# Gate and up projections by Strassen's seven products, and one down projection over all 44 hidden tiles, on 8 cores

## The chip, the cores and the metric

The program runs on 8 NeuronCores of one Trainium2 chip. Each core has its own engines: TensorE (PE, with its weight loads as PEld), VectorE (DVE), ScalarE (ACT), GpSimd (POOL), and SyncE (SP), which only issues DMAs here. The metric is the device time in microseconds of the slowest core; smaller is better. Two cores share one sequence of the batch. Cores with an even number ("even cores") have the role `ROLES[0]`, odd cores have `ROLES[1]`; the two roles differ in shapes and in memory maps.

## The reference

One layer of a transformer over a batch of 4 sequences of 2048 rows, width D = 2048, in float32:

- `x = x + attention(layernorm(x))`, 16 heads of 128, causal, with biases on Q, K, V and the output projection;
- `x = x + down(silu(gate(ln)) * up(ln))` with `ln = layernorm(x)`; gate and up are 2048 -> 5632, down is 5632 -> 2048. Their weights come as int32 values 0 to 255 and stand for `(wq - 128) * scale`, one scale for each output row.

The change touches only the second line.

## The kernel before, in words

**Split.** An even core owns the first 9 row tiles of its sequence (1152 rows), an odd core the last 7 (896 rows), and no core sends anything to another. Everything up to the output projection is as it was in both kernels: layer norm, the attention stage with heads taken one after the other, the output projection (`pe_o`, L875 in the profile), then transposes of the normalized rows (`pe_transpose_tile`, L736), which give `m.at`, the layer's input with the 2048 channels on the partitions in 16 chunks.

**Gate and up.** The 5632 hidden units are 44 tiles of 128, taken in 22 slices of 2 (`NSL`). For each slice the gate weights and then the up weights (4096 bf16 per partition, converted from int32 by the DMA; `load_gu`, issued on POOL at L386) are shifted by -128 on DVE (`dve_convert_gu`, L553). `pe_gu` (L900) then makes, for each of the 2 tiles and each part of the rows (3 parts of 384 on even cores, 2 of 448 on odd ones), one product: 16 matmuls, one for each chunk of 128 channels, accumulated in one PSUM bank. ACT turns a gate product into `silu(scale * gate)` (L727), and DVE multiplies an up product by its scale and that (`dve_a`, L578), which gives a piece of the hidden product `m.a` in bf16. Two banks serve gate, two serve up.

**Down.** There is no room for all 44 tiles of `m.a`, so the tiles are cut into groups (`gt`: six groups on even cores, four on odd ones). After each group, PE runs `pe_d` (L913) over the tiles of the group for all row tiles and all four blocks of 512 output columns, 8 to 12 matmuls each, and DVE adds each result to the residual `m.xa`, which is kept in SBUF in float32 (`dve_d`, L589). The down weights are shifted and also multiplied by their scale on DVE (`dve_convert_wd`, L560 and L564).

**What sets the order.** Each engine runs a list of instructions written out by hand, in program order, with a semaphore wait ahead of each. POOL's list (`pool_share`) holds the weight loads of this stage and, before it, four additions of the output bias to the residual (`add_bo`, L400). SP's list ends with the stores of the result, one for each 128x512 block, issued as soon as `dve_d` of the last group has made it.

## Time and profile before

| | |
|---|---|
| runs shown | 1779.95, 1784.36, 2121.18 us; median 1784.36 |
| span of the profiled execution, slowest core (core 5) | 1780.8 us |
| spans of the even cores | 1757.6 to 1763.3 us |
| spans of the odd cores | 1775.6 to 1780.8 us |
| busy on core 5: PE, DVE, ACT, POOL | 1718.1 (96%), 814.3 (46%), 416.5 (23%), 95.3 (5%) |
| core 5, gate and up matmuls (L900) | 534.8 us busy |
| core 5, down matmuls (L913) | 266.6 us busy |
| core 0, gate and up matmuls (L900) | 688.9 us busy |

The span runs from the first to the last instruction of a core. No other time of the profiled execution is listed: the median of the runs is 3.6 us above its span, and that is taken for what lies around the span. "Busy" of PE counts the union of its matmuls, which are pipelined, so the mean duration of one matmul is longer than the pace at which they follow each other; the pace is the busy time of a group divided by its count. In a row of the groups the last part is the time in which the engine stood idle just before these instructions, and what released it. The granted clock is TensorE's, as a share of 2.4 GHz.

### The profile page before, as it was taken

What the parts mean: (1) busy time and instruction counts of PE and PEld (TensorE: products, weight loads), DVE (VectorE), ACT (ScalarE), POOL (GpSimd) and SP (SyncE); (2) the same over time, 40 slices, a digit from 0 to 9 for tenths busy, and PEclk for the clock granted to TensorE, in tenths of its full rate; (3) what the DMA queues carried; (4) which work ended last, traced back from release to release, by engine and by line L of the source; (5) the groups of instructions that cost most, each with busy time, mean ns of one, the idle gap of its engine ahead of it and who ended that gap; (6) DMA issues with size and microseconds to landing.
All of it is one profiled execution on the core that took longest, in us unless ns stands there. A gap on an engine that the chain in (4) does not pass through costs nothing.

```text
span 1780.8 us, 25081 instructions; the slowest of 8 cores (1757.6 to 1780.8 us)
## 1 busy us (share of the span) xinstructions
PE 1718.1 (96%) x9840; PEld 883.7 (50%) x9840; DVE 814.3 (46%) x1035; ACT 416.5 (23%) x577; POOL 95.3 (5%) x122
## 2 busy tenths in 40 slices
PE   3999999999999999999798999999999999999999
PEld 1545555555555555555344555445554555445544
DVE  4735555555555555566556243223323343224333
ACT  1543444433433333344203111000110011000000
POOL 0000000000000000000240000000000000000000
PEclk9999999999999999999899999999999999999999
DMA  9633111131013111223676444235444654245413
GB/s 227 205 66 64 25 25 24 25 72 24 14 23 60 25 25 24 51 46 89 179 146 119 72 91 78 57 78 104 91 72 93 120 95 79 52 78 111 85 44 122
DMA packets 27529, 137.09 MB, mean 77 GB/s; under 512 B 3600, under 2 KB 3600, under 8 KB 17168
## 3 DMA queue, kind: packets, MB, share of 16 engines
q0 software_dynamic: 16416, 103.82, 31.7%
q1 hardware_dynamic: 10992, 31.60, 5.1%
q8 instruction: 84, 1.38, 0.3%
q14 instruction: 37, 0.30, 0.1%
HBM read 231.87 MB, written 7.34 MB: 134 GB/s over the span
## 4 chain that ended last, share of the span: by engine, by line
PE 90%; DVE 3%; issue 3%; DMA 2%; ACT 1%; DVEq 0%; POOL 0%; ACTq 0%; SPq 0%; POOLq 0%
PE PS L900 30%; PE PS L782 28%; PE PS L913 15%; PE PS L858 4%; PE PS L824 4%; PE PS L841 4%; PE PS L875 3%; DVE SM L500 2%; DMA AR<-wvp 1%; DMA AR<-x 1%; PE PS L736 1%; ACT AR L681 1%; PE PS L799 1%; ACT AR L660 0%; PE PS L826 0%
## 5 line engine op out<-in xcount | busy, mean ns | idle before, releaser
L782 PE MATMUL PS<-AR 128*128 128x512 bf16 (+1 forms) x2560 | 577.9, 375 | 7.6 <-ACT AR L660 7.6
L900 PE MATMUL PS<-AR 128*128 128x448 bf16 x2816 | 534.8, 353 | 0.8 <-ACT AR L727 0.8
L900 PEld LDWEIGHTS PS<-AR 128*128 128x128 bf16 x2816 | 275.7, 98 | 258.8 <-issue 2.5
L782 PEld LDWEIGHTS PS<-AR 128*128 128x128 bf16 x2560 | 242.0, 98 | 255.4 <-issue 12.1
L913 PE MATMUL PS<-AR 128*128 128x512 bf16 x1232 | 266.6, 379 | 1.3 <-DVE AR L578 1.3
L681 ACT ACTIVATE AR<-PS,SM 128x2048 bf16<-128x2048 f32 (+6 forms) x112 | 184.5, 1648 | 313.0 <-DVE SM L500 313.0
L500 DVE TENSOR_REDUCE SM<-PS 128x1 f32<-128x2048 f32 (+6 forms) x112 | 211.6, 1890 | 91.5 <-PE PS L826 88.0
L727 ACT ACTIVATE AR<-PS,SGP 128x448 f32<-128x448 f32 x88 | 55.7, 634 | 666.1 <-PE PS L900 666.1
L528 DVE COPY AR<-PS 128x1024 bf16<-128x1024 bf16 x224 | 132.1, 590 | 160.8 <-PE PS L841 160.2
L913 PEld LDWEIGHTS PS<-AR 128*128 128x128 bf16 x1232 | 120.5, 98 | 146.7 <-issue 1.7
L578 DVE SCALAR_TENSOR_TENSOR AR<-PS,SUP,AR 128x448 bf16<-128x448 f32 x88 | 60.2, 684 | 273.3 <-PE PS L900 273.3
L589 DVE TENSOR_TENSOR AR<-AR,PS 128x512 f32<-128x512 f32 x112 | 77.0, 688 | 222.9 <-PE PS L913 222.9
L841 PEld LDWEIGHTS PS<-IDT,AR 128*128 128x128 bf16 x1456 | 100.1, 98 | 63.1 <-issue 15.9
L841 PE MATMUL PS<-IDT,AR 128*128 128x128 bf16 x1456 | 118.6, 220 | 11.9 <-DVE AR L528 11.8
L824 PE MATMUL PS<-AR 128*128 128x512 bf16 (+3 forms) x400 | 97.7, 362 | 6.7 <-ACT AR L681 5.0
L858 PE MATMUL PS<-AR 128*128 128x512 bf16 (+1 forms) x448 | 84.8, 341 | 0.3
L512 DVE TENSOR_SCALAR AR<-AR,SM 128x2048 bf16<-128x2048 bf16 (+6 forms) x112 | 78.1, 697 | 12.0
L875 PE MATMUL PS<-AR 128*128 128x512 bf16 x350 | 76.4, 379 | 1.1 <-ACT AR L689 1.1
L553 DVE TENSOR_SCALAR AR<-AR 128x4096 bf16<-128x4096 bf16 x44 | 54.5, 1240 | 44.6 <-DMA AR<-wgp 34.0
L858 PEld LDWEIGHTS PS<-AR 128*128 128x128 bf16 x448 | 42.7, 98 | 37.5 <-issue 1.8
L674 ACT ACTIVATE AR<-PS 128x512 bf16<-128x512 f32 x64 | 38.1, 595 | 78.4 <-PE PS L782 78.4
L736 PE MATMUL PS<-IDT,AR 128*128 128x128 bf16 x368 | 26.6, 228 | 29.6 <-DVE AR L493 19.9
(44 smaller groups left out, 638.8 us busy)
## 6 DMA issues: line engine op xcount, KB each, us to landing
AR<-wgp POOLq DMA_DIRECT2D x22, 1024.0 KB, 8.0
AR<-wup POOLq DMA_DIRECT2D x22, 1024.0 KB, 8.2
AR<-x SPq DMA_DIRECT2D x16, 1024.0 KB, 8.0
AR<-wdp POOLq DMA_DIRECT2D x8, 1536.0 KB, 10.0
AR<-wdp POOLq DMA_DIRECT2D x8, 1280.0 KB, 9.6
AR<-wvp POOLq DMA_DIRECT2D x16, 512.0 KB, 9.0
AR<-wkp POOLq DMA_DIRECT2D x16, 512.0 KB, 5.2
AR<-wqp POOLq DMA_DIRECT2D x16, 512.0 KB, 5.3
```

The lines of the kernel that those rows point to most:

```text
L500: v.reduce_max(neg_max(k, i), psf[:, c0:c0 + r.width(j)], axis=AX.X, negate=True).then_inc(s_mx, 1)
L512: v.tensor_scalar_mul(p, p, row_rcp(k, i)).then_inc(s_sc, 1)
L528: v.tensor_copy(dst, src).then_inc(p_ev, 1)
L589: v.tensor_tensor(x_sl, x_sl, bank(4 + n % 4), ALU.add).then_inc(d_ev, 1)
L681: a.activation(m.pb[k % 2][:, c0:c0 + w], psf[:, c0:c0 + w], AF.Exp, bias=neg_max(k, i), scale=1.0, accum_out=row_sum(k, i)).then_inc(s_ex, 1)
L782: mm = t.matmul(out, lhs, rhs, start=(c == 0), stop=(c == NCH - 1))
L824: t.matmul(psf[:, a0:a1], q, m.kb[h % 2][:, a0 - c0:a1 - c0], start=True, stop=a1 < c1)
L841: mm = t.transpose(bank16(4)[:, col * 128:(col + 1) * 128], m.pb[k % 2][:, c0 + kt * 128:c0 + (kt + 1) * 128], IDT.ap())
L858: mm = t.matmul(bank(5)[:, q0:gw], m.vt[h // 4 % 2][:, v0:v0 + 128], m.pt[g][:, kt * gw + q0:(kt + 1) * gw], start=(kt == 0), stop=(kt == ...
L875: mm = t.matmul(bank(o_bank(n)), m.at[:, c0:c0 + 128], m.wo[dm][:, c * 512:(c + 1) * 512], start=(c == c1), stop=(c == NCH - 1))
L900: mm = t.matmul(bank(2 * up + p % 2)[:, 0:r.qw], w[:, w0:w0 + 128], m.at[:, c0:c0 + r.qw], start=(c == 0), stop=(c == NCH - 1))
L913: mm = t.matmul(bank(4 + n % 4), m.a[k][:, tt * 128:(tt + 1) * 128], m.wd[dm][:, k * 512:(k + 1) * 512], start=(k == 0), stop=(k == nk - 1))
```

## The change

**Seven products.** Slice 0 stays as it was, in plain products (`pe_plain`), with row parts of 288 (even) or 448 (odd). For the other 21 slices, gate and up are two sets s = 2 to 43 of weights, and each set is a 2x2 block matrix: 2 hidden tiles by 2 halves of the channels (8 chunks each), A11, A12, A21, A22. The rows are halved too: B11, B12, B21, B22 are a half of the channels by a part of `hw` rows (`hw` = 288 on even cores, which then need `ni` = 2 passes for each set; 448 and `ni` = 1 on odd ones). `pe_pass` makes seven products of 8 matmuls each in place of eight: M1 = (A11+A22)(B11+B22), M3 = A11(B12-B22), M4 = A22(B21-B11), M6 = (A21-A11)(B11+B12), M7 = (A12-A22)(B21+B22), M5 = (A11+A12)B22, M2 = (A21+A22)B11, each into the next of 8 PSUM banks in turn (`pe_ring_wait`: a product waits for the result of the product eight before it to be read).

**Sums.** The five sums of rows are made once, on DVE, on 8 chunks at a time. For each set DVE makes five sums of weight blocks of 1024 elements per partition: s1 in `dve_sum_wa` (behind a shift of half the weights), s5 and s2 in `dve_sum_wb`, two differences in `dve_diff_wb`; ACT shifts the other half (`act_shift_wb`). The four quadrants of the result are put together in SBUF in float32: ACT copies M3 and M4; DVE adds M1 to M3 ("T"); POOL adds M4 ("z"); DVE makes C22 by adding M6 ("F"), adds M7 ("E"), makes C12 by adding M5 and C21 by adding M2; POOL subtracts C12 from C11 ("sub0") and C21 from C22 ("sub1"). For gate sets ACT then runs two Silu over 576 or 896 elements, in place; for up sets DVE runs two multiplications of that width into `m.a` ("a0" and "a1", a1 in the next pass).

**Down, residual and queues.** All 44 tiles of `m.a` are kept, in the space of the residual among others. The residual is stored to a buffer in HBM, row tile by row tile, during the output projection's last block, and read back in 128x512 blocks at the end. One down projection follows over 44 tiles; its weights are shifted only, in three parts for each block of columns, and DVE multiplies each PSUM result by the scale and then adds it to the residual block. POOL's list now holds the weight loads and z, sub0 and sub1.

The diff, cut to its core. Only added lines and those around them are shown, and eight leading blanks of each line are left off.

```diff
+ ni=2, hw=288, dparts=[0, 12, 28, 44]),
...
+    gh=[f32(101376 + i * 4608, 4608) for i in range(2)], uc=[f32(110592, 4608)],
...
+    gh=[f32(78848, 7168)], uc=[f32(86016, 7168), f32(161280, 7168)],
...
+def pass_buf(r, m, n):
+    s, i = r.pass_of(n)
+    return m.gh[i] if s % 2 == 0 else m.uc[((s - 3) // 2 * r.ni + i) % len(m.uc)]
...
+def muls_before(r, m, n, row):
+    s, i = r.pass_of(n)
+    u = (s // 2 - 2) * r.ni + i if s % 2 == 0 else (s - 3) // 2 * r.ni + i - len(m.uc)
+    return r.nq + 2 * u + row + 1 if u >= 0 else r.nq
...
+    s.wait_ge(x1s, 16 * r.no)
+    s.wait_ge(a_mu, r.nq + 2 * (NSL - 1) * r.ni)
+    load_sd(s, m, 0)
+    load_sd(s, m, 1)
+    for n in range(nx):
+        load_x1(s, r, m, n)
     for n in range(nd):
         dm, tt = n // r.no, n % r.no
+        s.wait_ge(d_ev, n + 1)
         s.dma_start(out=y_out.ap()[tt * 128:(tt + 1) * 128, dm * 512:(dm + 1) * 512],
+                    in_=m.xs[n % nx]).then_inc(yst[n % nx], 16)
+        if n >= 2 and n - 2 + nx < nd:
+            s.wait_ge(yst[(n - 2) % nx], 16 * ((n - 2) // nx + 1))
+            load_x1(s, r, m, n - 2 + nx)
...
+def load_wa(g, m, s):
+    c0 = s // 2 * 4096
+    w_in = wg_in if s % 2 == 0 else wu_in
+    g.dma_start(out=m.ws[s % 2].raw[:, 0:2048], in_=w_in.ap()[:, c0:c0 + 2048]).then_inc(wal[s % 2], 16)
...
+def pool_z(g, r, m, n):
+    buf = pass_buf(r, m, n)
+    g.wait_ge(t_ev, n + 1)
+    g.wait_ge(m4_ev, n + 1)
+    x = quad(r, buf, 0, 0)
+    g.tensor_tensor(x, x, quad(r, buf, 1, 0), ALU.add).then_inc(z_ev, 1)
+def pool_sub(g, r, m, n, row):
+    buf = pass_buf(r, m, n)
+    if row == 0:
+        g.wait_ge(e_ev, n + 1)
+        g.wait_ge(c12_ev, n + 1)
+        x = quad(r, buf, 0, 0)
+        g.tensor_tensor(x, x, quad(r, buf, 0, 1), ALU.subtract).then_inc(c_sb, 1)
+    else:
+        g.wait_ge(f_ev, n + 1)
+        g.wait_ge(c21_ev, n + 1)
+        x = quad(r, buf, 1, 1)
+        g.tensor_tensor(x, x, quad(r, buf, 1, 0), ALU.subtract).then_inc(c_sb, 1)
...
     for dm in (0, 2, 3):
         add_bo(g, r, m, dm)
+    g.wait_ge(o_mm, 4 * r.no)
+    if r.first:
+        g.wait_ge(bo_ad, 4)
+        load_wd(g, r, m, 0, 0)
+    else:
+        load_wa(g, m, 1)
+        load_wb(g, m, 1)
+    g.wait_ge(g_mm, r.nq)
+    load_wa(g, m, 2)
+    load_wb(g, m, 2)
+    g.wait_ge(u_mm, r.nq)
+    load_wa(g, m, 3)
+    load_wb(g, m, 3)
+    for n in range(r.np):
+        s, i = r.pass_of(n)
+        if i == r.ni - 1 and s + 2 < 2 * NSL:
+            g.wait_ge(wb_rd, 4 * (s - 1))
+            g.wait_ge(m_mm, 7 * n + 3)
+            load_wa(g, m, s + 2)
+            g.wait_ge(m_mm, 7 * n + 5)
+            load_wb(g, m, s + 2)
+        if n == r.last_pass(2 * NSL - 2) + 1 and not r.first:
+            g.wait_ge(m_mm, 7 * n)
+            load_wd(g, r, m, 0, 0)
+        pool_z(g, r, m, n)
+        pool_sub(g, r, m, n, 0)
+        pool_sub(g, r, m, n, 1)
+    g.wait_ge(m_mm, 7 * r.np)
     load_wd(g, r, m, 0, 1)
     load_wd(g, r, m, 0, 2)
+    for p in range(3):
+        load_wd(g, r, m, 1, p)
+    for dm in range(2, 4):
+        g.wait_ge(d_mm, r.no * (dm - 1))
+        for p in range(3):
+            load_wd(g, r, m, dm, p)
...
+def dve_sum_wa(v, m, s):
+    w = m.ws[s % 2]
+    half = w.raw[:, 0:2048]
+    v.wait_ge(wal[s % 2], 16 * (s // 2 + 1))
+    v.tensor_scalar_add(half, half, -128.0).then_inc(wa_cv, 1)
+    v.wait_ge(wa_cv, s - 1)
+    v.tensor_tensor(w.s1, wblock(m, s, 0), wblock(m, s, 1), ALU.add).then_inc(wa_rd, 1)
+def dve_sum_wb(v, r, m, s):
+    w = m.ws[s % 2]
+    v.wait_ge(wb_cv, s - 1)
+    if s >= 4:
+        v.wait_ge(m_mm, 7 * (r.last_pass(s - 2) + 1))
+    v.tensor_tensor(w.s5, wblock(m, s, 0), wblock(m, s, 2), ALU.add).then_inc(wb_rd, 1)
+    v.tensor_tensor(w.s2, wblock(m, s, 3), wblock(m, s, 1), ALU.add).then_inc(wb_rd, 1)
+def dve_diff_wb(v, m, s):
+    a11, a22, a12, a21 = (wblock(m, s, b) for b in range(4))
+    v.tensor_tensor(a21, a21, a11, ALU.subtract).then_inc(wb_rd, 1)
+    v.tensor_tensor(a12, a12, a22, ALU.subtract).then_inc(wb_rd, 1)
...
+def dve_a(v, r, m, n, row):
+    s, i = r.pass_of(n)
+    t = s // 2 * 2 + row
+    u = (s - 3) // 2 * r.ni + i
+    v.wait_ge(c_sb, 2 * n + row + 1)
+    v.wait_ge(g_ev, r.nq + 2 * u + row + 1)
+    if t >= 12:
+        v.wait_ge(x1s, 16 * r.no)
+    c0 = 2 * i * r.hw
+    v.scalar_tensor_tensor(m.a[t][:, c0:c0 + 2 * r.hw], quad(r, pass_buf(r, m, n), row, 0, 2),
+                           SUP.ap()[:, t:t + 1], quad(r, m.gh[i], row, 0, 2),
+                           ALU.mult, ALU.mult).then_inc(a_mu, 1)
+def dve_pass(v, r, m, n):
+    s, i = r.pass_of(n)
+    ahead = s + 1 < 2 * NSL
+    buf = pass_buf(r, m, n)
+    c11, c12, c21, c22 = (quad(r, buf, row, half) for row in range(2) for half in range(2))
+    if ahead and r.ni == 1:
+        dve_sum_wa(v, m, s + 1)
+    if n and r.pass_of(n - 1)[0] % 2:
+        dve_a(v, r, m, n - 1, 1)
+    v.wait_ge(m_mm, 7 * n + 1)
+    v.wait_ge(m3_ev, n + 1)
+    v.tensor_tensor(c11, c12, ring(7 * n)[:, 0:r.hw], ALU.add).then_inc(t_ev, 1)
+    if ahead and r.ni == 2 and i == 0:
+        dve_sum_wa(v, m, s + 1)
+    v.wait_ge(m_mm, 7 * n + 4)
+    v.wait_ge(z_ev, n + 1)
+    v.tensor_tensor(c22, c11, ring(7 * n + 3)[:, 0:r.hw], ALU.add).then_inc(f_ev, 1)
+    v.wait_ge(m_mm, 7 * n + 5)
+    v.tensor_tensor(c11, c11, ring(7 * n + 4)[:, 0:r.hw], ALU.add).then_inc(e_ev, 1)
+    if ahead and i == r.ni - 1:
+        dve_sum_wb(v, r, m, s + 1)
+    v.wait_ge(m_mm, 7 * n + 6)
+    v.tensor_tensor(c12, c12, ring(7 * n + 5)[:, 0:r.hw], ALU.add).then_inc(c12_ev, 1)
+    if ahead and i == r.ni - 1:
+        dve_diff_wb(v, m, s + 1)
+    if n == r.np - 1:
+        dve_shift_wd(v, r, m, 0, 0)
+    if s % 2:
+        dve_a(v, r, m, n, 0)
+    v.wait_ge(m_mm, 7 * n + 7)
+    v.tensor_tensor(c21, c21, ring(7 * n + 6)[:, 0:r.hw], ALU.add).then_inc(c21_ev, 1)
+def dve_shift_wd(v, r, m, dm, p):
+    w = m.wd[dm % 2][p]
+    v.wait_ge(wdl[3 * (dm % 2) + p], 16 * (dm // 2 + 1))
+    v.tensor_scalar_add(w, w, -128.0).then_inc(wd_cv, 1)
+def dve_d(v, r, m, n):
+    dm = n // r.no
+    ps = ring(7 * r.np + n)
+    x = m.xs[n % len(m.xs)]
+    v.wait_ge(d_mm, n + 1)
+    v.wait_ge(sdl[dm % 2], 16 * (dm // 2 + 1))
+    v.tensor_tensor(ps, ps, m.sd[dm % 2], ALU.mult).then_inc(d_sc, 1)
+    v.wait_ge(d_sc, n + 1)
+    v.wait_ge(xsl[n % len(m.xs)], 16 * (n // len(m.xs) + 1))
+    v.tensor_tensor(x, x, ps, ALU.add).then_inc(d_ev, 1)
...
+    dve_shift_plain(v, m, 1)
+    v.wait_ge(o_mm, 5 * r.no)
+    v.wait_ge(ln_ev, 2 * (r.nt + r.no))
...
+    v.tensor_tensor(combo(r, m, 2), b21, b22, ALU.add).then_inc(h_cb, 1)
...
+    v.wait_ge(u_mm, r.nq // 2)
+    v.tensor_tensor(b21, b21, b11, ALU.subtract).then_inc(h_cb, 1)
+    dve_sum_wa(v, m, 2)
+    for q in range(r.nq // 2, r.nq - 1):
+        dve_a_plain(v, r, m, q)
+    v.wait_ge(b12_rd, 1)
+    v.tensor_tensor(b12, b12, b22, ALU.subtract).then_inc(h_cb, 1)
+    dve_a_plain(v, r, m, r.nq - 1)
+    dve_sum_wb(v, r, m, 2)
+    dve_diff_wb(v, m, 2)
+    for n in range(r.np):
+        dve_pass(v, r, m, n)
+    dve_a(v, r, m, r.np - 1, 1)
+    dve_shift_wd(v, r, m, 0, 1)
+    dve_shift_wd(v, r, m, 0, 2)
+    for n in range(4 * r.no):
+        dve_d(v, r, m, n)
+        dm, tt = n // r.no, n % r.no
+        if dm < 3 and tt in (1, 3, 5):
+            dve_shift_wd(v, r, m, dm + 1, tt // 2)
...
+    for q, (i, half, row) in enumerate(r.plain[0]):
+        a.wait_ge(g_mm, q + 1)
+        a.activation(quad(r, m.gh[i], row, half), bank(plain_bank(r, 0, q))[:, 0:r.hw], AF.Silu,
+                     scale=SGP.ap()[:, row:row + 1]).then_inc(g_ev, 1)
+    act_shift_wb(a, m, 2)
+    for n in range(r.np):
+        act_pass(a, r, m, n)
+def act_shift_wb(a, m, s):
+    half = m.ws[s % 2].raw[:, 2048:4096]
+    a.wait_ge(wbl[s % 2], 16 * (s // 2 + 1))
+    a.activation(half, half, AF.Identity, bias=sm(41)).then_inc(wb_cv, 1)
+def act_pass(a, r, m, n):
+    s, i = r.pass_of(n)
+    buf = pass_buf(r, m, n)
+    a.wait_ge(m_mm, 7 * n + 2)
+    a.wait_ge(a_mu, muls_before(r, m, n, 0))
+    a.activation(quad(r, buf, 0, 1), ring(7 * n + 1)[:, 0:r.hw], AF.Identity).then_inc(m3_ev, 1)
+    a.wait_ge(m_mm, 7 * n + 3)
+    a.wait_ge(a_mu, muls_before(r, m, n, 1))
+    a.activation(quad(r, buf, 1, 0), ring(7 * n + 2)[:, 0:r.hw], AF.Identity).then_inc(m4_ev, 1)
+    if s + 1 < 2 * NSL and i == r.ni - 1:
+        act_shift_wb(a, m, s + 1)
+    if s % 2 == 0:
+        act_silu(a, r, m, n, 0)
+        act_silu(a, r, m, n, 1)
+def act_silu(a, r, m, n, row):
+    s, i = r.pass_of(n)
+    x = quad(r, m.gh[i], row, 0, 2)
+    a.wait_ge(c_sb, 2 * n + row + 1)
+    a.activation(x, x, AF.Silu, scale=SGP.ap()[:, s + row:s + row + 1]).then_inc(g_ev, 1)
...
+def ring(j):
+    return bank(j % 8)
...
+def pe_ring_wait(t, r, j):
+    if j >= 8:
+        t.wait_ge(evs[(j - 8) % 7], (j - 8) // 7 + 1)
+    else:
+        for q in range(r.nq):
+            if plain_bank(r, 1, q) == j:
+                t.wait_ge(a_mu, q + 1)
+def pe_product(t, r, j, w, h):
+    pe_ring_wait(t, r, j)
+    for c in range(8):
+        mm = t.matmul(ring(j)[:, 0:r.hw], w[:, c * 128:(c + 1) * 128], h[:, c, :],
+                      start=(c == 0), stop=(c == 7))
+    mm.then_inc(m_mm, 1)
+def pe_pass(t, r, m, n):
+    s, i = r.pass_of(n)
+    w = m.ws[s % 2]
+    b11, b12, b21, b22 = (own_half(r, m, k, half)[:, :, i, :] for k in range(2) for half in range(2))
+    h1, h6, h7 = (combo(r, m, x)[:, :, i, :] for x in range(3))
+    if n == 0:
+        t.wait_ge(g_ev, r.nq)
+        t.wait_ge(h_cb, 1)
+    if i == 0:
+        t.wait_ge(wa_rd, s - 1)
+    pe_product(t, r, 7 * n, w.s1, h1)
+    if n == 0:
+        t.wait_ge(h_cb, 5)
+    pe_product(t, r, 7 * n + 1, wblock(m, s, 0), b12)
+    pe_product(t, r, 7 * n + 2, wblock(m, s, 1), b21)
+    if i == 0:
+        t.wait_ge(wb_rd, 4 * (s - 2) + 3)
+    pe_product(t, r, 7 * n + 3, wblock(m, s, 3), h6)
+    if i == 0:
+        t.wait_ge(wb_rd, 4 * (s - 2) + 4)
+    pe_product(t, r, 7 * n + 4, wblock(m, s, 2), h7)
+    pe_product(t, r, 7 * n + 5, w.s5, b22)
+    pe_product(t, r, 7 * n + 6, w.s2, b11)
...
+    dm, tt = n // r.no, n % r.no
+    t.wait_ge(wd_cv, 3 * dm + p + 1)
+    if dm == 0 and p == 2:
+        t.wait_ge(a_mu, r.nq + 2 * (NSL - 1) * r.ni)
...
+            pe_ring_wait(t, r, 7 * r.np + n)
         else:
...
+    k0, k1 = r.dparts[p], r.dparts[p + 1]
+    for k in range(k0, k1):
+        mm = t.matmul(ring(7 * r.np + n), m.a[k][:, tt * 128:(tt + 1) * 128],
+                      m.wd[dm % 2][p][:, (k - k0) * 512:(k - k0 + 1) * 512], start=(k == 0), stop=(k == NHT - 1))
+    if p == 2:
+        mm.then_inc(d_mm, 1)
...
+    for q in range(2, r.nq):
+        pe_plain(t, r, m, 0, q)
+    for q in range(r.nq):
+        pe_plain(t, r, m, 1, q)
+    for n in range(r.np):
+        pe_pass(t, r, m, n)
+    early = min(8, r.no)
+    for p in range(3):
+        for n in range(early):
+            pe_d_part(t, r, m, n, p)
+    for n in range(early, 4 * r.no):
+        for p in range(3):
+            pe_d_part(t, r, m, n, p)
```

## Rows read from the trace of the kernel before

**Rows 1.** Spans of the cores: span, mean granted TensorE clock.

```profile
core 0: 1760.8 us, clock 0.997
core 5: 1780.8 us, clock 0.993
```

**Rows 2.** Groups by shape, core 5: count, busy us, mean ns, idle before, releaser.

```profile
L900 PE MATMUL PS<-AR 128*128 128x448 bf16 x2816 | 534.8, 353 | 0.8 <-ACT AR L727 0.8
...
L589 DVE TENSOR_TENSOR AR<-AR,PS 128x512 f32<-128x512 f32 x112 | 77.0, 688 | 222.9 <-PE PS L913 222.9
...
L578 DVE SCALAR_TENSOR_TENSOR AR<-PS,SUP,AR 128x448 bf16<-128x448 f32 x88 | 60.2, 684 | 273.3 <-PE PS L900 273.3
L727 ACT ACTIVATE AR<-PS,SGP 128x448 f32<-128x448 f32 x88 | 55.7, 634 | 666.1 <-PE PS L900 666.1
...
L681 ACT ACTIVATE AR<-PS,SM 128x1920 bf16<-128x1920 f32 x16 | 29.8, 1861 | 40.7 <-DVE SM L500 40.7
...
L400 POOL TENSOR_TENSOR AR<-AR 128x3584 f32<-128x3584 f32 x4 | 27.9, 6999 | 0.0
L564 DVE TENSOR_TENSOR AR<-AR 128x6144 bf16<-128x6144 bf16 x8 | 26.9, 3358 | 0.8
...
L512 DVE TENSOR_SCALAR AR<-AR,SM 128x1280 bf16<-128x1280 bf16 x16 | 13.8, 860 | 1.7
L512 DVE TENSOR_SCALAR AR<-AR,SM 128x2048 bf16<-128x2048 bf16 x16 | 12.0, 753 | 1.7
```

**Rows 3.** Groups by shape, core 0.

```profile
L900 PE MATMUL PS<-AR 128*128 128x384 bf16 x4224 | 688.9, 326 | 1.1 <-ACT AR L727 1.1
...
L578 DVE SCALAR_TENSOR_TENSOR AR<-PS,SUP,AR 128x384 bf16<-128x384 f32 x132 | 81.6, 618 | 380.5 <-PE PS L900 380.5
L727 ACT ACTIVATE AR<-PS,SGP 128x384 f32<-128x384 f32 x132 | 76.7, 582 | 885.9 <-PE PS L900 885.9
...
L564 DVE TENSOR_TENSOR AR<-AR 128x4096 bf16<-128x4096 bf16 x16 | 36.7, 2292 | 1.7
L400 POOL TENSOR_TENSOR AR<-AR 128x4608 f32<-128x4608 f32 x4 | 35.6, 8946 | 0.0
```

**Rows 4.** Timeline of core 5 while POOL adds: start us, us, engine, line.

```profile
867.44 6.99 POOL L400 TENSOR_TENSOR AR<-AR 128x3584 f32<-128x3584 f32 x1
867.85 0.69 DVE L528 COPY AR<-PS 128x1024 bf16<-128x1024 bf16 x1 [2.02 <-PE PS L841]
868.46 0.68 DVE L536 TENSOR_TENSOR AR<-AR,PS 128x512 f32<-128x512 f32 x1
...
869.32 5.48 DVE L512 TENSOR_SCALAR AR<-AR,SM 128x1280 bf16<-128x1280 bf16 x1
```

**Rows 5.** Timeline of core 5: two engines behind one gate product.

```profile
1110.70 0.64 ACT L727 ACTIVATE AR<-PS,SGP 128x448 f32<-128x448 f32 x1 [2.39 <-PE PS L900]
1111.09 0.53 POOL L386 DMA_DIRECT2D AR<-wup  x1 [10.54 <-PE PS L900]
```

**Rows 6.** Timeline of core 0: a chain over DVE and ACT, and 16 transposes.

```profile
701.01 0.26 DVE L480 BATCH_NORM_AGGREGATE SM<-BNS 128x2 f32<-128x24 f32 x1
701.37 0.29 ACT L648 ACTIVATE SM<-SM 128x1 f32<-128x1 f32 x1 [2.39 <-DVE SM L480]
...
701.77 0.16 DVE L489 RECIPROCAL SM<-SM 128x1 f32<-128x1 f32 x1 [0.49 <-ACT SM L648]
...
703.43 1.06 PE L736 MATMUL PS<-IDT,AR 128*128 128x128 bf16 x16
```

**Rows 7.** Timeline of core 5 around the first gate product.

```profile
972.57 0.61 PE L736 MATMUL PS<-IDT,AR 128*128 128x128 bf16 x8 [2.58 <-ACT AR L660]
...
974.29 4.29 PE L900 MATMUL PS<-AR 128*128 128x448 bf16 x16
```

**Rows 8.** DMA issues, core 5: KB each, median us from issue to landing.

```profile
AR<-wkp POOLq DMA_DIRECT2D x16, 512.0 KB, 5.2
...
AR<-wop POOLq DMA_DIRECT2D x4, 2048.0 KB, 13.6
```

340 lines of the change are left out of this document (158 added, 182 removed).

## Prediction

> **What bounds the kernel now.** First the spans of the cores: odd cores end last, core 5 at 1780.8 us, even core 0 at 1760.8 [rows 1], so two roles have to be followed. Then the groups: the gate and up matmuls fill 534.8 us on core 5 and 688.9 us on core 0, with about 1 us of idle time ahead of them [rows 2, 3]. So PE sets the time of this stage before the change, and DVE, ACT and POOL work under it. The pace of a matmul is 534.8/2816 = 0.190 us at 448 columns and 688.9/4224 = 0.163 at 384. The slope is 0.42 ns a column, so 288 columns take 0.123 us. Last the timelines, for what one engine costs another [rows 4 to 7].
>
> **What PE saves.** Even cores: 256 plain matmuls and 84 passes of 56, all of 288 columns: 4960 x 0.123 = 610 us against 689, so -79. Odd cores: 2480 x 0.190 = 471 against 535, so -64. That would be the gain if PE stayed full. One pass is 6.9 us of PE on even cores (a product 0.98) and 10.6 on odd ones (1.52).
>
> **What the passes ask of the others.** Durations, with lengths scaled along the lines through the rows [rows 2, 3]: a DVE addition of a PSUM bank, 0.69 at 512, is 0.46 at 288 and 0.62 at 448. A multiplication into `m.a` goes from 0.618 (384) and 0.684 (448) to 0.82 at 576 and 1.15 at 896. A bf16 sum on DVE: (3358-2292)/2048 = 0.52 ns an element, so 0.69 for 1024. The shift of 2048: 0.75. POOL: (6999 and 8946 at 3584 and 4608) 0.73 at 288, 1.04 at 448. ACT: copies 0.50 and 0.63, Silu 0.74 and 1.00, the shift of half the weights 1.97. DVE's own work is 2 x 5 x 0.46 + 0.75 + 5 x 0.69 = 8.8 us for a gate set on even cores (two passes, 13.8 of PE), 12.1 for an up set; on odd cores 7.3 and 9.6 against 10.6. It fits. But the steps of a pass wait for each other across three engines, and the wait for the next pass closes a loop: ACT's copies M3 and M4 stand behind its second Silu, which waits for sub1 on POOL, which waits for C21, the last DVE step of the pass; T waits for M3, z for T, F for z. PE is not in this loop: the 8 banks let it run seven products ahead. It waits when the loop is slower than PE.
>
> A hand-off costs 0.10 us: DVE ends at 701.27 and ACT starts at 701.37, ACT ends at 701.66 and DVE starts at 701.77 [rows 6]. Two DVE steps with no wait between start 0.61 apart for 0.69 long, so the second saves 0.08 [rows 4]. **The block.** A DVE scaling that usually takes 0.86 [rows 2] took 5.48 and ended at 874.80, 0.37 after POOL's addition ended at 874.43 [rows 4]. So an addition on POOL and a DVE step that works in SBUF alone exclude each other. A DVE step with PSUM as a source ran beside POOL in its usual 0.68. I let z, sub0 and sub1 exclude all DVE steps on SBUF alone: shifts, weight sums, a0, a1. For the bf16 sums no row shows it. Bounds: none of it, or all; I take all, as the one meeting in the rows went.
>
> Even cores, from C21 of one pass to C21 of the next, in us after it:
> - gate, first half of the rows to second: sub1 ends 1.2, second Silu 2.1, copies 3.1, T 3.2, z 4.0, F and E 4.9, s5 and s2 6.4, C12 6.8, differences 8.0, C21 **8.4**
> - gate to up: sub0 held by the differences, sub1 1.1, Silus 2.0, copies 3.0, T 3.1, shift 3.7, z 4.4, s1 5.1, F and E 5.9, C12 6.3, sub0 7.1, a0 8.0, C21 **8.4**
> - up, first to second: sub1 0.8, a1 1.7, T 2.1, copy M4, which waits for a1 as there is one buffer, 2.3, z 3.2, F and E 4.1, s5 and s2 5.3, C12 5.7, differences 6.9, sub0 (held) 7.6, a0 8.5, C21 **8.9**
> - up to gate: sub1 0.8, a1 1.7, T 2.1, shift 2.7, z 3.5, s1 4.2, F and E 4.9, C12 5.3, C21 **5.7**
>
> Sum 31.4 us for four passes, where PE needs 27.5. Odd cores:
> - gate to up: shift (held by sub0) 1.2, sub1 2.2, second Silu 3.4, copies 4.6, T 4.7, z 5.8, F and E 7.1, s5 and s2 8.3, C12 8.8, differences 10.1, sub0 11.1, a0 12.4, C21 **12.9**
> - up to gate: shift 0.6, sub1 1.7, s1 2.4, a1 3.4, T 4.0, z 5.2, F and E 6.5, s5 and s2 7.7, C12 8.2, differences 9.5, C21 **10.1**
>
> Sum 23.0 for two passes, PE 21.3. Without any exclusion: 29.4 and 19.8 (then PE's 21.3).
>
> **What POOL's start costs.** No row has a POOL addition released by DVE. Behind the same gate product ACT starts at 1110.70 and POOL at 1111.09 [rows 5], 0.39 later, but that is a DMA issue. Ends: 0 and 0.4 for each start. By rows nothing decides between them; I take the middle, 0.2. At 0.4 the four lists grow by 0.6, 0.3, 0.7 and 0.4, as some starts are held by DVE anyway: +2.0 for four passes, and 0.7 for two on odd cores. At 0.2: **32.4** and **23.3**.
>
> The Trainium skill ("SBUF — State Buffer", section "Who interferes with whom") says that a VectorE instruction with two SBUF inputs and a GpSimd instruction that reads SBUF hold one shared pair for the whole instruction, so the later one is stopped. The scaling at 869.32 agrees with the rule's other half, for the fast modes; for two inputs no run here shows it. With it the lists stand as above; without it, with the shifts alone excluded, they are 0.8 and 1.7 shorter. The skill ("GPSIMD Engine Reference", section "Elementwise — side-by-side cycle accounting") has 4497 ns for a two-input float32 addition of 2048 elements; the line through the two POOL rows gives 4.08 us there. By an estimate from that page four passes on even cores would be some 0.6 longer and the time 1805.
>
> **The edges.** POOL issues the loads of set 3 at the end of the plain products; half a set of 512 KB lands in 5.2 us or more [rows 8], so DVE's first T or s1 is late: the loop starts 5 us (even) and 6 (odd) behind the plain products. Last two passes on even cores: no weight sums (-5.6), but the shift of the first down part ahead of a0 (+1.8): -3.8. On odd cores that part is loaded only from the start of the last pass, 2 MB in 13.6 us [rows 8], and its shift of 2.3 comes behind it: +4.4. Its cover, if it came earlier, would be the pass itself. The next parts are issued behind the last sub1 on POOL and need 14 + 2 us; the first part is 8 x 12 x 0.216 = 21 us (even) or 24 (odd) of down matmuls, which hides them by some 2 us. Down matmuls are the same in number and shape, and their 512 columns keep their pace. DVE has two steps of 0.69 for each result of 9.5 us: hidden, but for the last one (+0.8). After the idle time ahead of down the first matmuls are slow: the 16 at 974.29, behind 2.6 us of idle PE, took 4.29 in place of 3.04 [rows 7]. With that and a late part, +4 in all. The stores of 7 or 9 MB of residual on SP lie beside the last output block and the plain products, nothing else is queued behind them, and the readers of that space come at tile 12: 0. The slice of plain products is 31.5 (even) and 24.3 (odd). The loads on POOL ahead of z are issued while it would wait: 0.
>
> **The sum.** Even: 31.5 + 5 + 21 x 32.4 - 3.8 = 713.1 against 688.9, so +24; with +4 the span is 1789. Odd: 24.3 + 6 + 21 x 23.3 + 4.4 = 524.0 against 534.8, so -11; with +4: 1774. The slowest core is now an even one, and with the 3.6 us around the span of the profiled execution (median 1784.4 against 1780.8) the time is **1792 us**, +0.5%. The gain on PE goes into waits of about 1.2 us a pass.
>
> **Rivals.** First, faster: POOL starts at once and the sums are not excluded, or the lists are 5% shorter than drawn. Then even cores come to 29.4 for four passes and end at 1726, odd ones are bound by PE (21 x 21.3, span 1732), and the time is 1736. It is over 2% faster (below 1748.7) if four passes take 30.3 or less and two passes on odd cores 21.9 or less. For it: ACT and DVE hand over in 0.1. Against: the 5.48 us row. Second, slower: POOL as a step of the loop is late. From a start of 0.46 after its release, that is 33.7 for four passes, the time passes 1820; at 0.6 it is 34.4 and 1835, at 0.8 it is 1856. For it: the only released start of POOL in the rows is already 0.39 late. Against: it is a DMA issue. Part of this case is that PE's short waits bring the low clock, as at 974.29; then a pass of PE would take up to twice 6.9 and cover the loop. Third, a 288-column matmul is no faster than one of 384, because each needs its weights loaded: 4960 x 0.163 = 809, time near 1888. Sixteen transposes of 128 columns in 1.06 us, 0.066 each [rows 6], speak against it.
>
> **Chances.** Forecast (three-engine loop sets the pace, own range 1755 to 1820) 0.52; faster 0.20; slower 0.28, of which 0.02 is the third rival. The range from 1742 to 1840 leaves out about 0.1 at each end: below it lies the first rival at 1736, above it a start of POOL of over 0.6. Two per cent, some 36 us, is what can be told from no change. Faster 0.20, same 0.52, slower 0.28.
>
> **What would show it.** In the profile after, on an even core: four passes at 32.4 us; PE with about 15% idle in the stage, released by DVE (banks, weight sums); DVE waiting for POOL (z) and ACT (M3); POOL additions near 0.73; shifts and sums of DVE stretched where they meet them. An even core as the slowest. PE full in the passes would mean that the loop was overdrawn; POOL rows over 1 us, that POOL is the late one; a DVE without idle time, that its own work was underestimated.

## The result, and the profile after

The median of the changed kernel is 1777.6 us, beside 1783.3 us of the kernel before on the same chip: a ratio of 0.997, 95% interval 0.996 to 0.998. The forecast was 1792, slower by 0.5%; the kernel became faster by 0.3%. The time lies in the range from 1742 to 1840 and within 2% of before, but it moved the other way, by more than its interval. Ratios and intervals, here and below, compare executions in which no die of the chip ran at a lower clock than the other; one of the eight of the changed kernel, at 1920.57 us, was not such a one.

The spans of the cores come first: core, span, granted TensorE clock, of the kernel after.

```profile
core 0: 1772.5 us, clock 0.987
...
core 4: 1774.8 us, clock 0.987
core 5: 1758.2 us, clock 0.992
```

The roles have changed places, as forecast: an even core is now the last, where core 5 was [rows 1]. Core 0 became 12 us longer (forecast +28), core 5 became 23 us shorter (forecast -7). Next the groups of core 4, an even core: line, engine, operation, shapes, count, busy us, mean ns of one, idle before and its releasers.

```profile
L1151 PE MATMUL PS<-AR 128*128 128x288 bf16 x4704 | 601.9, 290 | 62.2 <-DVE AR L706 59.3 <-DVE AR L834 1.0
...
L504 POOL TENSOR_TENSOR AR<-AR 128x288 f32<-128x288 f32 x84 | 79.7, 949 | 192.7 <-DVE AR L753 192.7
L495 POOL TENSOR_TENSOR AR<-AR 128x288 f32<-128x288 f32 x84 | 77.0, 916 | 99.9 <-DVE AR L742 84.9 <-ACT AR L945 14.9
...
L509 POOL TENSOR_TENSOR AR<-AR 128x288 f32<-128x288 f32 x84 | 66.8, 795 | 93.4 <-DVE AR L761 93.4
...
L707 DVE TENSOR_TENSOR AR<-AR 128x1024 bf16<-128x1024 bf16 x42 | 53.2, 1267 | 0.0
L692 DVE TENSOR_TENSOR AR<-AR 128x1024 bf16<-128x1024 bf16 x42 | 45.2, 1076 | 4.4
L742 DVE TENSOR_TENSOR AR<-AR,PS 128x288 f32<-128x288 f32 x84 | 37.8, 450 | 101.1 <-ACT AR L942 101.1
L747 DVE TENSOR_TENSOR AR<-AR,PS 128x288 f32<-128x288 f32 x84 | 37.6, 448 | 57.3 <-POOL AR L495 39.5 <-PE PS L1151 17.8
...
L942 ACT ACTIVATE AR<-PS 128x288 f32<-128x288 f32 x84 | 33.4, 398 | 118.1 <-DVE AR L727 109.2 <-PE PS L1151 8.8
...
L706 DVE TENSOR_TENSOR AR<-AR 128x1024 bf16<-128x1024 bf16 x42 | 28.7, 683 | 0.0
```

Read it as a circle: T (line 742) waits 101.1 us for ACT's copy, C22 (747) waits 39.5 for POOL's z (495), z waits 84.9 for T, sub0 (504) waits for C12, and PE, which had 1.1 us of idle time in this stage before [rows 3], waits 62.2 us, 59.3 of it for the weight difference that DVE makes late in a pass. No engine is full. Two bf16 operations of DVE stretch where POOL adds: 1.08 (line 692) and 1.27 us (line 707) against 0.68 (line 706).

The pace can be read in one row of the line of T: duration min/median/max in ns, first and last start in us.

```profile
L742 DVE TENSOR_TENSOR AR<-AR,PS x84: 444/452/456, 760.8 to 1419.3; 128x288 f32<-128x288 f32 x84
```

That is 658.5 us for 83 passes, so **31.73 us for four passes** where the forecast had 32.4. On core 5 the same row runs from 1012.8 to 1479.1, 22.75 us for two passes, where the forecast had 23.3. This is the measure used below, for every kernel.

The four kinds of passes can be told apart by the ends of C21 (line 761). In the timeline of core 4 it starts at 1004.42, 1013.54, 1019.16, 1028.78 and 1036.69; between these lie, in turn, the passes up first to second, up to gate, gate first to second, and gate to up. The table has the means over all passes of the stage but the last two, beside the forecast's lists, with POOL starting at once and with the 0.2 us that it took (half of the growth that it gives for 0.4).

| from C21 to C21, core 4 | forecast, start at once | forecast, start 0.2 us later | measured |
|---|---|---|---|
| gate, first to second | 8.4 | 8.7 | 9.11 |
| gate to up | 8.4 | 8.55 | 7.90 |
| up, first to second | 8.9 | 9.25 | 9.11 |
| up to gate | 5.7 | 5.9 | 5.60 |
| sum | 31.4 | 32.4 | 31.72 |

### The profile page after: what moved, and what is told of

It reads as the page before. It is cut to its first block, busy times and chain, and to the rows that moved or that the text cites. A ratio compares the mean times of both kernels' runs of the same rounds, so it can differ in the third digit from the quotient of the medians.

```text
span 1774.8 us, 29996 instructions; the slowest of 8 cores (1745.0 to 1774.8 us)
## 1 busy us (share of the span) xinstructions
PE 1633.5 (92%) x10928; PEld 1019.0 (57%) x10928; DVE 872.1 (49%) x1638; ACT 463.5 (26%) x828; POOL 340.6 (19%) x413
## 4 chain that ended last, share of the span: by engine, by line
PE 70%; DVE 11%; issue 7%; ACT 5%; POOL 3%; DMA 2%; DVEq 0%; ACTq 0%; POOLq 0%; SPq 0%
PE PS L1192 19%; PE PS L1011 19%; PE PS L1151 17%; PE PS L1110 5%; PE PS L1087 2%; ACT AR L935 2%; PE PS L1053 2%; PE PS L1070 2%; PE PS L1133 2%; DVE SM L630 2%; PE PS L1028 2%; DVE AR L702 2%; POOL AR L509 1%; DVE AR L706 1%; DVE AR L753 1%
## 5 line engine op out<-in xcount | busy, mean ns | idle before, releaser
L1151 PE MATMUL PS<-AR 128*128 128x288 bf16 x4704 | 601.9, 290 | 62.2 <-DVE AR L706 59.3
L1151 PEld LDWEIGHTS PS<-AR 128*128 128x128 bf16 x4704 | 460.3, 99 | 203.6 <-issue 84.2
L1011 PE MATMUL PS<-AR 128*128 128x384 bf16 (+1 forms) x2112 | 393.0, 342 | 26.8 <-ACT AR L872 15.9
L1192 PE MATMUL PS<-AR 128*128 128x512 bf16 x1584 | 344.0, 380 | 4.9 <-DVE AR L766 4.9
L1011 PEld LDWEIGHTS PS<-AR 128*128 128x128 bf16 x2112 | 201.8, 98 | 186.5 <-issue 36.3
L1192 PEld LDWEIGHTS PS<-AR 128*128 128x128 bf16 x1584 | 155.4, 98 | 193.4 <-issue 7.9
L630 DVE TENSOR_REDUCE SM<-PS 128x1 f32<-128x1152 f32 (+2 forms) x144 | 109.7, 817 | 83.7 <-PE PS L1055 83.7
L885 ACT ACTIVATE AR<-PS,SM 128x1152 bf16<-128x1152 f32 (+2 forms) x144 | 112.5, 790 | 142.4 <-DVE SM L630 142.4
L504 POOL TENSOR_TENSOR AR<-AR 128x288 f32<-128x288 f32 x84 | 79.7, 949 | 192.7 <-DVE AR L753 192.7
L727 DVE SCALAR_TENSOR_TENSOR AR<-AR,SUP 128x576 bf16<-128x576 f32 x84 | 68.5, 815 | 73.3 <-POOL AR L509 48.8
L1110 PE MATMUL PS<-AR 128*128 128x512 bf16 x450 | 100.0, 384 | 1.2 <-ACT AR L893 1.2
L495 POOL TENSOR_TENSOR AR<-AR 128x288 f32<-128x288 f32 x84 | 77.0, 916 | 99.9 <-DVE AR L742 84.9
L742 DVE TENSOR_TENSOR AR<-AR,PS 128x288 f32<-128x288 f32 x84 | 37.8, 450 | 101.1 <-ACT AR L942 101.1
L935 ACT ACTIVATE AR<-AR,SM 128x2048 bf16<-128x2048 bf16 x42 | 83.8, 1996 | 7.5 <-DMA AR<-wgp 7.5
L509 POOL TENSOR_TENSOR AR<-AR 128x288 f32<-128x288 f32 x84 | 66.8, 795 | 93.4 <-DVE AR L761 93.4
L1110 PEld LDWEIGHTS PS<-AR 128*128 128x128 bf16 x450 | 44.1, 99 | 54.1 <-issue 3.7
L747 DVE TENSOR_TENSOR AR<-AR,PS 128x288 f32<-128x288 f32 x84 | 37.6, 448 | 57.3 <-POOL AR L495 39.5
## 6 DMA issues: line engine op xcount, KB each, us to landing
AR<-x SPq DMA_DIRECT2D x4, 2304.0 KB, 12.9
```

Of the source, the lines that this page charges most:

```text
L495: g.tensor_tensor(x, x, quad(r, buf, 1, 0), ALU.add).then_inc(z_ev, 1)
L504: g.tensor_tensor(x, x, quad(r, buf, 0, 1), ALU.subtract).then_inc(c_sb, 1)
L509: g.tensor_tensor(x, x, quad(r, buf, 1, 0), ALU.subtract).then_inc(c_sb, 1)
L630: v.reduce_max(neg_max(k, i), psf[:, c0:c0 + r.width(j)], axis=AX.X, negate=True).then_inc(s_mx, 1)
L727: v.scalar_tensor_tensor(m.a[t][:, c0:c0 + 2 * r.hw], quad(r, pass_buf(r, m, n), row, 0, 2), SUP.ap()[:, t:t + 1], quad(r, m.gh[i], row, 0 ...
L885: a.activation(m.pb[k % 2][:, c0:c0 + w], psf[:, c0:c0 + w], AF.Exp, bias=neg_max(k, i), scale=1.0, accum_out=row_sum(k, i)).then_inc(s_ex, 1)
```

## The experiments

The theory is the forecast's: a loop of waits over DVE, POOL and ACT sets the pace of the even cores, and PE only follows. Its rivals: PE is held by something else (the late weight differences, the low clock behind them); the sheer amount of DVE's work; POOL as such is slow; the loads on POOL stand in the way. In the diffs `v` is DVE, `g` POOL, `a` ACT and `t` PE.

**The Silus taken out of the loop.**

```diff
 # act_pass(n): M3, M4, shift, then the Silus
-            if s % 2 == 0:
-                act_silu(a, r, m, n, 0)
-                act_silu(a, r, m, n, 1)
+            if n and r.pass_of(n - 1)[0] % 2 == 0:
+                act_silu(a, r, m, n - 1, 0)
+                act_silu(a, r, m, n - 1, 1)
```

> Only ACT's order is changed: the two Silu of a gate pass now come behind the copies M3 and M4 of the next pass. Theory A (a loop over DVE, ACT and POOL sets the pace, 31.7 us for four passes on even cores, 22.8 for two on odd ones): the Silus and the wait for sub1 leave the loop in two passes of four, PE becomes the bound (27.5 and 21.3 us), even cores lose some 70 us, odd ones 25 to 30, and the time goes from 1777 to about 1725. Rival B (PE is slow by itself: low clock after each wait, weight differences that come late): at most 5 us are gained, the time stays near 1773. Rival C (the amount of DVE work): no change, 1777.

Ratio 0.971 (0.969 to 0.973) to the kernel before. Four passes on core 4 take 29.03 us, two on core 5 take 21.46. The groups of core 4:

```profile
L1151 PE MATMUL PS<-AR 128*128 128x288 bf16 x4704 | 589.2, 286 | 20.3 <-DVE AR L706 15.5 <-ACT AR L945 1.5 <-DVE AR L834 1.0
...
L742 DVE TENSOR_TENSOR AR<-AR,PS 128x288 f32<-128x288 f32 x84 | 37.3, 444 | 0.7 <-ACT AR L942 0.7
```

T's wait for ACT falls from 101.1 to 0.7 us, PE's idle time from 62.2 to 20.3. Not one instruction was removed; only the order on ACT changed. By passes, the two behind a gate pass fell from 9.11 and 7.90 to 8.16 and 6.14 us, and the other two stayed at 9.12 and 5.60. So the loop through ACT is real and was the bound of these two passes. The theory had expected all of PE's pace, 27.5 us and a time near 1725; the even cores stay 1.5 us above that pace, and the median of the executions compared is 1729.65.

**All of a pass's additions on DVE.** z, sub0 and sub1 leave POOL:

```diff
-                pool_z(g, r, m, n)
-                pool_sub(g, r, m, n, 0)
-                pool_sub(g, r, m, n, 1)
 # dve_pass, behind T and the weight sum
+            v.wait_ge(t_ev, n + 1)
+            v.wait_ge(m4_ev, n + 1)
+            v.tensor_tensor(c11, c11, c21, ALU.add).then_inc(z_ev, 1)
 # behind C21, which comes ahead of a0 now
+            v.tensor_tensor(c11, c11, c12, ALU.subtract).then_inc(c_sb, 1)
+            v.tensor_tensor(c22, c22, c21, ALU.subtract).then_inc(c_sb, 1)
+            if s % 2:
+                dve_a(v, r, m, n, 0)
```

> z, sub0 and sub1 are done by DVE in place of POOL, each behind the step whose result it reads; POOL keeps its loads only. Theory A: three steps of 0.8 us with hand-offs both ways and the mutual exclusion leave the loop, and three of about 0.4 (even) or 0.55 (odd) come in; DVE's work becomes 25.5 us for four passes and 20.2 for two, under PE's 27.5 and 21.3. PE becomes nearly the bound, the time is about 1725 to 1740. Rival C (DVE's amount of work sets the pace): DVE gets some 90 us more work and the kernel becomes slower, 1800 or more. Rival B: 1777.

Ratio 0.965 (0.963 to 0.967), the best here: 27.98 us for four passes on core 4, 21.06 for two on core 5. The even cores end at 1690 to 1692 us, the odd ones at 1711 to 1717, and the time, 1719, is below the 1725 to 1740 expected. The group of core 4, and a window of core 1 (an odd core) in the stage: window, length, then busy us of PE, PEld, DVE, ACT and POOL with counts, granted clock, DMA share, GB/s.

```profile
L1157 PE MATMUL PS<-AR 128*128 128x288 bf16 x4704 | 581.5, 286 | 7.0 <-DVE AR L703 5.7 <-DVE AR L840 1.0
```

```profile
1020.00:1400.00 380.00, 380.00 (x2011) 196.54 (x2010) 336.51 (x541) 140.57 (x145) 37.49 (x71) 1.00 0.60 100
```

DVE got more work (336.5 of 380 us busy, where the same window of the changed kernel has 310.0) and the kernel got faster, so the amount of DVE's work was not the bound. On the odd cores PE is full; they now set the time.

**Both together.** 

> Both changes of e1_late_silu and e2_no_pool_adds. In e2_no_pool_adds PE is 100% busy in the passes of the odd cores, which end last, so Theory A expects no further gain there: 1715 to 1720 in all, even cores a few us shorter than 1692. If ACT's Silus were still in the way of odd cores, 1710 or less.

Ratio 0.966 (0.964 to 0.968): even spans 1681 to 1685 us, odd ones 1711 to 1717.5. Nothing more is gained, since the odd cores, full on PE, end last.

**The load issued behind z.** Only the second half of a load (`load_wb`) moves behind z on POOL's queue:

```diff
                     load_wa(g, m, s + 2)
-                    g.wait_ge(m_mm, 7 * n + 5)
-                    load_wb(g, m, s + 2)
                 pool_z(g, r, m, n)
+                if i == r.ni - 1 and s + 2 < 2 * NSL:
+                    g.wait_ge(m_mm, 7 * n + 5)
+                    load_wb(g, m, s + 2)
```

> POOL issues the second half of a set's load behind z in place of ahead of it. Theory A with the load as a part of the loop: z of every second pass starts up to 0.9 us earlier on even cores, half of it in passes where nothing else is later: 10 to 19 us off even cores, time 1760 to 1768. If the load's wait is covered, as the prediction had it: 1777, no change.

Ratio 0.992 (0.990 to 0.994), beside 0.997 (0.996 to 0.998): 31.39 us for four passes, 0.34 less, times 21 is 7 us, where 10 to 19 were expected. All of it is in the second passes of gate sets, 8.77 us in place of 9.11. In the timeline of the changed kernel, core 4, the cost can be seen (start us, us, engine, line, what ended the idle time):

```profile
1021.25 0.58 POOL L476 DMA_DIRECT2D AR<-wgp  x1 [0.31 <-issue]
...
1022.21 0.45 DVE L742 TENSOR_TENSOR AR<-AR,PS 128x288 f32<-128x288 f32 x1 [2.60 <-ACT AR L942]
...
1023.21 0.53 POOL L481 DMA_DIRECT2D AR<-wgp  x1 [1.39 <-PE PS L1151]
1023.75 0.81 POOL L495 TENSOR_TENSOR AR<-AR 128x288 f32<-128x288 f32 x1
```

T ended at 1022.66 and z could have started some 0.2 us behind it; POOL stood at line 481, waiting for PE's fifth product, and z came 1.1 us behind T. This happens in some sets only: DVE's weight shift (line 690) of one set starts between 31.15 and 32.53 us after that of two sets before, once the stage has begun. With the load behind z it is 31.1 to 31.5 in nearly all of them.

**A delay on POOL ahead of each z.** A fill of 128x256 float32 of its own, which nobody reads:

```diff
             x = quad(r, buf, 0, 0)
+            g.memset(DUM.ap(), 0.0)
             g.tensor_tensor(x, x, quad(r, buf, 1, 0), ALU.add).then_inc(z_ev, 1)
```

> POOL clears a scratch area of 256 float32 a partition ahead of each z, 84 times on even cores, with the wait for T and M4 still ahead of it. By its length in the profile (0.2 to 0.3 us expected) Theory A says that nearly all of it shows on even cores: 84 x 0.25 = 21 us, time about 1797. Rivals B and C: it is hidden, 1777.

Ratio 1.010 (1.008 to 1.012); even cores 1795 to 1798 us, some 23 more; four passes 32.84 us, 1.11 more. The groups of core 4:

```profile
L496 POOL MEMSET DUM<- 128x256 f32 x84 | 40.9, 487 | 97.2 <-DVE AR L744 82.9 <-ACT AR L947 14.3
...
L749 DVE TENSOR_TENSOR AR<-AR,PS 128x288 f32<-128x288 f32 x84 | 38.1, 454 | 98.2 <-POOL AR L497 96.8 <-PE PS L1153 1.3
...
L694 DVE TENSOR_TENSOR AR<-AR 128x1024 bf16<-128x1024 bf16 x42 | 29.1, 692 | 4.4
```

The expectation was a fill of 0.2 to 0.3 us that shows nearly in full. The fill takes 0.31 us alone and 0.67 in the first passes, where it meets DVE's weight shift; of the 40.9 us of fills, 1.11 x 21 = 23 came out. So the time came near the 1797 expected with a longer fill that shows in part. By passes: a first pass takes 0.44 or 0.45 us more, as the weight sum s1, which z now misses, is back at 0.69 from 1.08; a second pass of a gate set 0.25; a second pass of an up set nothing, as DVE waits there for ACT's shift of the weights. What a delay at z costs depends on what stands beside it in that pass.

**The first difference ahead of s5.** PE waits 59 us for a weight difference; here it is made two places earlier, and PE waits for a lower count:

```diff
 # dve_sum_wb: s2, then the first difference
+            v.tensor_tensor(w.s2, a21, a22, ALU.add).then_inc(wb_rd, 1)
+            v.wait_ge(wb_rd, 4 * (s - 2) + 1)
+            v.tensor_tensor(a21, a21, a11, ALU.subtract).then_inc(wb_rd, 1)
 # dve_diff_wb: s5, then the second difference
 # pe_pass
-                t.wait_ge(wb_rd, 4 * (s - 2) + 3)
+                t.wait_ge(wb_rd, 4 * (s - 2) + 2)
```

> The changed kernel with DVE's four sums of the second half in another order: s2, difference A21-A11, C12, s5, difference A12-A22, and PE waits for the first difference by that. The difference for which PE waits up to 2.2 us before a gate set (and after which its clock is granted at half) is ready about 1 us earlier; DVE's and POOL's steps are the same in number and length. Theory A (PE is not in the loop): even cores change by less than 5 us, time 1773 to 1778. Rival B (PE's waits for weight differences and the low clock behind them cost time): 21 such places times 1 us or more, time 1755 or less.

Ratio 1.001 (1.000 to 1.002), some 8 us slower than the changed kernel, and 32.13 us for four passes. The group of core 4:

```profile
L1155 PE MATMUL PS<-AR 128*128 128x288 bf16 x4704 | 601.1, 290 | 71.1 <-DVE AR L711 39.4 <-DVE AR L704 30.0 <-DVE AR L838 1.0
```

Theory A's bound of 5 us on the even cores was missed: they are 8 to 10 us longer. The cause can be read in DVE's timeline on core 4 (line 704 is the first difference, 709 is s5, 711 the second difference):

```profile
1014.05 0.69 DVE L704 TENSOR_TENSOR AR<-AR 128x1024 bf16<-128x1024 bf16 x1
...
1015.02 0.69 DVE L709 TENSOR_TENSOR AR<-AR 128x1024 bf16<-128x1024 bf16 x1
1015.81 1.10 DVE L711 TENSOR_TENSOR AR<-AR 128x1024 bf16<-128x1024 bf16 x1
```

The sum s2 (line 702) starts at 1013.25. A sum that waits for another of DVE's own starts 0.79 or 0.80 us behind it, where two sums without a wait start 0.60 or 0.61 apart, and the new order has two such waits. Against this the second difference is held less by POOL, 1.10 us in place of 1.28. The second passes are 0.2 us longer each, 42 of them 8 us. PE's wait did not become shorter, part of it only moved to the second difference (71.1 us in all, 62.2 before), so this run alone does not show what less waiting of PE would give; the run with the later Silus does. There the differences stayed where they were, and PE's idle time fell by 42 us with the loop. The row that names what PE waits for names where the loop reaches PE, not what makes it long.

**Additions on POOL that nobody waits for.** All adds on DVE as in the second run, and POOL adds six times a pass, 160 elements of float32, in scratch of its own:

```diff
+                for x, k in enumerate((1, 1, 4, 4, 6, 6)):
+                    g.wait_ge(m_mm, 7 * n + k)
+                    g.wait_ge(dum_set, 6 * n + x + 1)
+                    g.tensor_tensor(DUM.ap()[:, 0:160], DUM.ap()[:, 160:320], DUM.ap()[:, 160:320],
+                                    ALU.add).then_inc(dum_set, 1)
```

> e2_no_pool_adds with six additions of 160 float32 in a scratch area on POOL in each pass, about 0.5 us each, that no engine waits for. What is left is the exclusion alone. If POOL and a DVE step with two SBUF inputs exclude each other, DVE's weight sums (0.69) and additions within SBUF are stretched where they meet one, DVE on odd cores (9.4 us of work in 10.6) comes to its limit, and the time grows by 5 to 20 us over e2_no_pool_adds (1719). If only the shifts are excluded: 1719 to 1722 and sums of 0.69.

Ratio 0.974 (0.972 to 0.976) against 0.965 without them; even cores 1731 to 1736 us, some 42 more, odd ones 1717 to 1726. The groups of core 4:

```profile
L1165 PE MATMUL PS<-AR 128*128 128x288 bf16 x4704 | 583.1, 286 | 44.5 <-DVE AR L711 42.5 <-ACT AR L959 1.0 <-DVE AR L848 1.0
L594 POOL TENSOR_TENSOR DUM<-DUM 128x160 f32<-128x160 f32 x504 | 319.8, 635 | 97.9 <-PE PS L1165 37.7 <-POOL DUM L594 2.3
...
L707 DVE TENSOR_TENSOR AR<-AR 128x1024 bf16<-128x1024 bf16 x42 | 39.4, 938 | 0.0
L712 DVE TENSOR_TENSOR AR<-AR 128x1024 bf16<-128x1024 bf16 x42 | 38.8, 923 | 0.0
L755 DVE TENSOR_TENSOR AR<-AR,PS 128x288 f32<-128x288 f32 x84 | 38.2, 455 | 9.1 <-DVE AR L752 0.5
```

No semaphore ties these additions to DVE, yet s2 and the second difference take 0.94 and 0.92 us instead of 0.68. Steps of DVE that read PSUM keep their 0.45. So the stretch is exclusion itself and not a wait that the trace hides. The 18 us lie in the range that was expected, 5 to 20, but not on the path: the odd cores, whose DVE was to come to its limit, grew by some 8 us, and the even cores, which had room below them, by 42 and now end last.

**Only z on DVE.** As the second run, with sub0 and sub1 left on POOL.

> Of POOL's three additions only z moves to DVE; sub0 and sub1 stay. Theory A: z with its hand-offs costs about 1.05 us in each pass on POOL and about 0.5 on DVE, and the loads no longer stand ahead of it: 0.6 to 0.9 us off each pass on even cores, 84 passes: 50 to 70 us, bounded below by PE; odd cores 0.5 x 42 = 20 off. Time about 1730 to 1745. Rival (the exclusion of sub0 and sub1, not z, makes the loop long): 1765 or more.

Ratio 0.996 (0.994 to 0.997). The odd cores fell by some 20 us (to 1725 to 1738), the even ones not at all (1772 to 1775; four passes 31.64 against 31.73). The 1730 to 1745 expected by the theory was missed, and 1776 is where its rival had it (1765 or more): on the even cores z was worth nothing. In the timeline of this kernel, core 4, two stretches of second passes and first passes say why:

```profile
1006.35 0.45 DVE L741 TENSOR_TENSOR AR<-AR,PS 128x288 f32<-128x288 f32 x1
...
1006.83 1.99 ACT L937 ACTIVATE AR<-AR,SM 128x2048 bf16<-128x2048 bf16 x1
...
1008.99 0.69 DVE L700 TENSOR_TENSOR AR<-AR 128x1024 bf16<-128x1024 bf16 x1 [0.57 <-ACT AR L937]
...
1015.82 0.69 DVE L689 TENSOR_SCALAR AR<-AR 128x2048 bf16<-128x2048 bf16 x1
1016.61 0.69 DVE L691 TENSOR_TENSOR AR<-AR 128x1024 bf16<-128x1024 bf16 x1
1017.22 0.45 DVE L746 TENSOR_TENSOR AR<-AR 128x288 f32<-128x288 f32 x1
```

In a second pass of an up set DVE comes to the sum s5 earlier and waits there for ACT's shift of the weights; from T to s5 it is 2.64 us, and 2.65 in the changed kernel. In a first pass POOL did z beside DVE's shift and s1; on DVE it is 0.45 us more, against which s1 is no longer stretched: from T to C21 it is 3.42 us, and was 3.26. Only in a second pass of a gate set, where no load stands ahead of z any more, was something gained: 8.70 us in place of 9.11, which two first passes of 0.16 us more and a second pass of an up set of 0.08 more use up.

**Only the differences on DVE.** This asks which of the three additions carried the second run's gain: z stays on POOL, the load goes behind it, sub0 and sub1 go to DVE, behind a C21 that comes ahead of a0, as in the second run.

```diff
                     load_wa(g, m, s + 2)
+                    pool_z(g, r, m, n)
                     g.wait_ge(m_mm, 7 * n + 5)
                     load_wb(g, m, s + 2)
+                else:
+                    pool_z(g, r, m, n)
-                pool_z(g, r, m, n)
-                pool_sub(g, r, m, n, 0)
-                pool_sub(g, r, m, n, 1)
```

> Only the two differences of a pass (C11 less C12, C22 less C21) leave POOL for DVE, behind C21; z stays POOL's and the second half of a load is issued behind it. Theory A, from the run with z alone on DVE (even cores 31.65 us per four passes against 31.73: z on DVE costs its 0.45 us of DVE where POOL did it beside the weight steps, so z's place is worth nothing there, and the gain of the run without POOL adds, 27.92 us, came from the differences and their hand-offs): even cores at 27.5 to 28.0 us per four passes, spans near 1690; odd cores, whose z of 448 columns (1.13 us and 0.25 of hand-offs) stands in the loop in every pass, 20 to 35 us above the 1711 to 1717 that they had without POOL adds, and they set the time: 1735 to 1750. Theory B: z on POOL (0.80 and 0.25 us) holds DVE in the even cores too, and only both moves together gave the gain: even spans 1720 or more. Theory C: with the differences gone nothing stands in the odd cores' loop that PE does not cover: odd spans at 1711 to 1717 and the time 1720.

Ratio 0.966 (0.964 to 0.969): the even cores as in A, 1693 to 1697 us and 27.68 for four passes; the odd cores as in C, 1709 to 1721 and 21.09 for two passes. The groups of core 4:

```profile
L1157 PE MATMUL PS<-AR 128*128 128x288 bf16 x4704 | 579.1, 286 | 2.6 <-DVE AR L840 1.0 <-issue 0.6 <-DVE AR L706 0.4
L495 POOL TENSOR_TENSOR AR<-AR 128x288 f32<-128x288 f32 x84 | 75.8, 903 | 324.2 <-DVE AR L742 294.8 <-ACT AR L951 26.2 <-PE PS L1157 3.0
```

PE has almost no idle time with z still on POOL. The differences were the costly part of the loop: each was followed by a step that waited for it and a hand-off there and back. In the changed kernel, core 4:

```profile
1002.07 0.44 DVE L753 TENSOR_TENSOR AR<-AR,PS 128x288 f32<-128x288 f32 x1
1002.65 0.80 POOL L504 TENSOR_TENSOR AR<-AR 128x288 f32<-128x288 f32 x1 [1.79 <-DVE AR L753]
1003.69 0.82 DVE L727 SCALAR_TENSOR_TENSOR AR<-AR,SUP 128x576 bf16<-128x576 f32 x1 [1.18 <-POOL AR L504]
```

C12 ends at 1002.51, sub0 starts at 1002.65 and ends at 1003.45, and the multiplication that needs it starts at 1003.69: 1.18 us for a step that takes DVE 0.45. In a second pass of a gate set, which has no multiplication and so no other order, the pass fell from 8.77 us (the run with the load behind z) to 7.87. In the passes around up sets the place of C21 changed too, and what that order alone gives, with the differences left on POOL, is not shown. On the odd cores the differences alone were enough (21.09 us for two passes, of which PE needs 21.06); z alone brought 22.75 down to 21.83.

**z by role.** z on DVE on odd cores, on POOL on even ones, differences on DVE.

> As the last, but z is DVE's on the odd cores (448 columns, one pass per set) and POOL's on the even ones (288 columns, two passes per set). Theory A: even cores as in the last run (near 1690 us), odd cores as without POOL adds (1711 to 1717, TensorE busy without a gap), time 1717 to 1721, the same as without POOL adds since the odd cores set it. Theory B: even cores 1720 or more and setting the time. If the even cores fall below 1685, z on POOL beside the weight steps is better than on DVE.

Ratio 0.965 (0.962 to 0.968), not to be told from the last or from the second run: even cores 1693 to 1694 us, odd ones 1718 to 1722. The even cores are as A had them, the odd ones a few us above the 1711 to 1717 expected (other executions have them between 1708 and 1722); below 1685, which would have made z better on POOL, the even ones did not fall.

## Why the prediction was wrong

**Right: what TensorE needs.** 4704 x 0.123 = 579 us for the passes of an even core, and 579.1 and 581.5 us in the two runs in which PE hardly waited; 2352 x 0.190 = 447 on odd cores, 445.1 measured. The third rival (288 columns no faster than 384) is out.

**Right: the mechanism.** Pace set by the loop, PE idle and released by DVE, z waiting, an even core last, the saving on PE given back in waits. PE was busy for 578.8 of 640 us from 760 to 1400, so idle for 10%, where 15% was forecast. The edit of ACT's order showed the loop, and the idle additions the exclusion. One reading behind the exclusion was off, to its favour: the scaling at 869.32 "usually takes 0.86" is a mean that has the 5.48 us in it; the 15 others of that shape took 0.55.

**Wrong: the size of the loop, by 2%, and in it the price of POOL's start.** This is the step that turned the sign. The forecast's 21 x 32.4 is 680.4 us, the measured 21 x 31.73 is 666.3: -14.1. Within it, by rows and by the table of passes above:

- POOL's start was put at 0.2 us beyond a hand-off, the middle between 0 and 0.4, and that middle made 31.4 into 32.4. C12 ends at 1002.51 and sub0 starts at 1002.65: 0.14, of which 0.10 was in the lists already. From T to z, where POOL still passes a second wait, for M4, that was met before, it is 0.20:

```profile
1015.90 0.45 DVE L742 TENSOR_TENSOR AR<-AR,PS 128x288 f32<-128x288 f32 x1
1016.26 0.68 DVE L690 TENSOR_SCALAR AR<-AR 128x2048 bf16<-128x2048 bf16 x1
1016.55 1.05 POOL L495 TENSOR_TENSOR AR<-AR 128x288 f32<-128x288 f32 x1 [1.63 <-DVE AR L742]
```

  So the extra is 0.05 to 0.1, which by the forecast's own scale is +0.25 to +0.5 for four passes in place of +1.0, and 11 to 16 us less in the time: enough for the sign. The only released start of POOL before [rows 5] was a DMA issue, and it misled.
- The other steps were off as well, in both directions, and nearly cancel; that is luck. Gate to up is 0.50 us shorter than the list even with POOL starting at once. Most of it is there when T ends, 2.66 us behind C21 where the list has 3.1: the copies on ACT were put at 0.50 each, one behind the other, and they take 0.40, the second starting 0.29 behind the first (1021.71 and 1022.00).
- Gate first to second is 0.71 longer. 0.34 of it is the load: "The loads on POOL ahead of z: 0" was wrong. The cover named, that POOL would be waiting anyway, ends where z is released before PE's fifth product. And the lists let the two differences of DVE run through and hold sub0; in the trace sub0 gets in between them and stops the second (1.28 us in place of 0.68).
- An addition on POOL is 0.80 us alone, not 0.73. The Trainium skill ("GPSIMD Engine Reference", section "Elementwise — side-by-side cycle accounting") has 4497 ns for 2048 elements, 1.10 times the rows' 4.08; the estimate that scales 0.73 by it gives 0.80, and that agrees with the trace.

**Wrong: odd cores.** Two passes take 22.75 us, not 23.3: -11.6 over 21. Here too the lists missed both ways: gate to up took 11.95 us where the list has 12.9, up to gate 10.79 where it has 10.1, POOL's start not counted. And the edges, put at 6 + 4.4, are 2.8: from the first matmul of the passes (1004.8) to the first of down (1485.3) it is 480.5 us on core 5, and 21 x 22.75 is 477.7. The shift of the first down part was not late: it starts at 1482.80 with no idle time ahead of it, though PE then waits 4.71 us for it. The stage is 19.2 us below the forecast's 499.7; a plain slice of 28.0 us in place of 24.3 and a start 2.5 us later (976.8, and 974.3 before) give some of it back, and the span is 1758 in place of 1774. This did not touch the time, since the even cores set it.

**The edges, and what lies around the span.** On core 4 the plain products begin at 721.9, the first T follows at 760.8, down starts at 1425.2 and the span ends at 1774.8. From the first gate product to the end it is 1052.9 us, and was 1760.8 - 721.8 = 1039.0 on core 0: +14 where the sum had +28. From the end of the plain products (756.1) to down it is 669.1 us, where the forecast had 5 + 680.4 - 3.8 = 681.6: -12.5, so -14.1 of the loop and +1.6 of its edges (the last passes end 1.9 us ahead of the loop's pace, and not 3.8). All the rest, the plain products (34.2, not 31.5), the late part and the tail, is -1.6 against the forecast. The low clock was there: PE is idle for 2.20 us ahead of 1011.94, and then (columns as above, granted clock third from the end):

```profile
1002.70:1009.70 7.00, 7.00 (x58) 5.38 (x55) 3.45 (x7) 3.01 (x4) 3.38 (x5) 1.00 0.41 56
...
1011.90:1013.00 1.10, 1.06 (x8) 0.71 (x8) 1.10 (x2) 0.00 (x0) 0.45 (x1) 0.94 1.04 156
1013.00:1014.00 1.00, 1.00 (x5) 0.59 (x5) 0.98 (x2) 0.00 (x0) 0.00 (x0) 0.50 0.71 127
1014.00:1016.00 2.00, 2.00 (x11) 1.23 (x9) 0.84 (x2) 0.00 (x0) 0.79 (x1) 0.50 0.01 2
1016.00:1018.00 2.00, 2.00 (x17) 1.57 (x16) 1.90 (x3) 0.00 (x0) 1.05 (x1) 0.93 0.00 0
```

It fell to 1.2 GHz (0.50) and came back to 2.4. PE's busy time is 601.9 us, beside 579.1 where it hardly waits, so the waits also cost PE some 23 us of slower matmuls; but the passes behind have room for it, as PE needs 27.5 of 31.7 us. The part of the second rival that let the low clock cover the loop did not come about. Last, the profiled execution took 1776.4 us at a span of 1774.8, so 1.6 around it, not 3.6: another -2. Sum: 1792.6 - 12.5 - 1.6 - 2 = 1776.5, against 1776.4.

**The rivals.** Faster (0.20): the mechanism it needs, PE as the bound, is what the kernel would have had without the loop; the run that took the Silus out of it came to 1730 us, those that took the differences off POOL, and put no idle additions there, to 1719 to 1723, all better than the 1736 worked out. Slower (0.28): a start of POOL of 0.46 or more is ruled out by the 0.14 and 0.20. Exclusion of the bf16 sums, taken in full, was right: the trace agrees with the rule of the Trainium skill ("SBUF — State Buffer", section "Who interferes with whom") for two inputs in SBUF, 1.27 us against 0.68.

## What to carry to other kernels

Where steps of one unit of work go round several engines and the next unit waits for the last step, write the loop out and compare its length with the bound engine, as here; then look for what can leave the loop rather than for what is slow: the Silus moved behind the next copies gave 2.6% for no instruction at all. A small step that is handed to another engine costs two hand-offs and the other engine's pace, and is worth it only where nobody waits for it soon. And where a forecast hangs on one price between two bounds and the answer is a few us, the middle of the bounds is no more than a guess: the sign here was decided by 0.1 to 0.15 us of POOL's start.

## What the runs showed of the hardware

- Hand-offs with two-input operations: DVE to POOL 0.14 us (C12 to sub0) or 0.20 (T to z), ACT to POOL 0.15 (M4 to z, at 1007.37 and 1007.52), POOL to DVE 0.11 (z to C22) or 0.24 (sub0 to the multiplication), POOL to ACT 0.09.
- The 0.20 of T to z has one more wait, met before, between the release and the operation; that this is what takes the 0.06 was not tested.
- How the exclusion goes: in the timeline of core 4 an operation of POOL gets in between two operations of DVE that stand back to back, and the second of DVE's is stopped until POOL is done.

```profile
1011.01 0.68 DVE L706 TENSOR_TENSOR AR<-AR 128x1024 bf16<-128x1024 bf16 x1
1011.24 1.11 POOL L504 TENSOR_TENSOR AR<-AR 128x288 f32<-128x288 f32 x1 [2.92 <-DVE AR L753]
1011.61 1.28 DVE L707 TENSOR_TENSOR AR<-AR 128x1024 bf16<-128x1024 bf16 x1
1011.94 15.62 PE L1151 MATMUL PS<-AR 128*128 128x288 bf16 x112 [2.20 <-DVE AR L706]
```

  POOL's 1.11 reach 0.66 beyond the end of L706, close to its 0.80 alone; L707 ends 0.54 behind POOL, close to its 0.68. L707 holds DVE for nearly twice its own length.
- A fill on POOL (128x256 float32) takes 0.31 us alone and 0.67 where it starts during DVE's weight shift, which keeps its 0.68; the fill then ends 0.25 us behind the shift.
- Two DVE steps of 0.68 us start 0.60 us apart; 0.79 to 0.80 apart if the second waits for the first by a semaphore.
- Four kernels, with three divisions of the additions between POOL and DVE and with the Silus early or late, end at ratios of 0.965 and 0.966: once PE is full on the odd cores, the rest of the tuning cannot be seen in the time.
